# Scatter-added rows of 128 numbers instead of 136, and out-edges counted by one-hot products on TensorE

### Which function is being tuned?

```python
edge_index = jnp.stack([src, dst])          # 106250 edges, sorted by dst; 6250 nodes, rows of 128 float32
h = jnp.maximum(_layernorm(x, axis=-1), 0.0)
x = x + _L0_gnn_ref(h, ...)                 # attention over edges
h = jnp.maximum(_layernorm(x, axis=-1), 0.0)
x = x + _L1_gnn_ref(h, src, dst, ...)       # the layer that the change touches
...
x = x + _L2_gnn_ref(h, ...)                 # a mean for each relation
...
x = x + _L3_gnn_ref(h, ...)                 # attention with edge features

def _L1_gnn_ref(feat, src, dst, W_in, b_in, W_out, b_out, w_ih, w_hh, b_ih, b_hh):
    def _seg_mean(vals, idx, num_nodes):
        s = jax.ops.segment_sum(vals, idx, num_segments=num_nodes)
        cnt = jax.ops.segment_sum(jnp.ones((vals.shape[0],), vals.dtype), idx, num_segments=num_nodes)
        return s / jnp.maximum(cnt, 1.0)[:, None]
    h = feat
    feat_in = h @ W_in.T + b_in
    feat_out = h @ W_out.T + b_out
    a_in = _seg_mean(feat_in[src], dst, N)
    a_out = _seg_mean(feat_out[dst], src, N)
    a = jnp.concatenate((a_in, a_out), axis=1)
    h = _gru_cell(a, h, w_ih, w_hh, b_ih, b_hh)
    return h
```

### Which lines change?

The scattered rows, the eight tables, their zeroing and their read-back go from 136 to 128 numbers a row. The counts are made otherwise: `mean_in` splits each edge's source number into its low seven bits and its block (`src_low`, `src_high`; masked edges get -1), DVE makes one-hot matrices of both in `scatter_out`, and PE adds their products (128x128 by 128x50) over all steps into one PSUM bank, copied out once at the end. ACT no longer writes the count columns. The bank is had by taking two of the four `psE` banks away.

```diff
--- before.py
+++ after.py
@@ -194,6 +194,10 @@
         self.free = self.sb("steps_of_tile", [1, W], I32)
         self.strg = self.sb("target_scores", [P, nb, s.heads0])
         self.ahead = self.big[:, 2 * nb * 136 - W:2 * nb * 136]
+        self.spare = 2 * nb * 136 - 3 * W
+        self.src_low = self.big[:, self.spare:self.spare + W]
+        self.src_high = self.big[:, self.spare + W:self.spare + 2 * W]
+        self.outs = self.sb("out_edges", [P, nb])
         self.sidx = self.sb("scatter_rows", [P, W], I32)
         self.low = self.sb("minus_max", [P, -(-S // 8) + 1])
         self.tops = self.sb("running_max", [1, -(-S // 8) + 1])
@@ -211,7 +215,7 @@
         self.t_h = self.scratch("t_h", (rows, D))
         self.t_rel = self.scratch("t_rel", (rows, s.rels, D))
         self.t_sent = self.scratch("t_sent", (rows, D))
-        self.t_out = [self.scratch(f"t_out{k}", (rows + P, 136)) for k in range(TABLES)]
+        self.t_out = [self.scratch(f"t_out{k}", (rows + P, D)) for k in range(TABLES)]
         self.t_relrow = self.scratch("t_relrow", (W * P,))
         self.t_srcrow = self.scratch("t_srcrow", (W * P,))
 
@@ -1126,7 +1130,7 @@
             selT = at.take([P, G, B * P])
             own = at.take([P, G, B * 8])
             w2 = at.take([P, G, B])
-            nought = at.take([P, 136])
+            nought = at.take([P, D])
             banks = [self.ps(f"{name}_p{j}", c) for j in range(8)]
             psO, psW = (banks[0:4], banks[4:8]) if means else (banks, None)
             block = c.enter_context(nc.Block())
@@ -1148,7 +1152,7 @@
                             act.wait_ge(q["summed"], n * s.steps // (len(pieces) + 1))
                         act.dma_start(self.t_out[k].rearrange("(b p) d -> p b d", p=P)[:, a:b, :],
                                       nought[:].rearrange("p (o d) -> p o d", o=1)
-                                      .broadcast_to([P, b - a, 136])).then_inc(zeroed, 16)
+                                      .broadcast_to([P, b - a, D])).then_inc(zeroed, 16)
                     act.wait_ge(zeroed, 16 * len(pieces))
 
             @block.sync
@@ -1270,6 +1274,7 @@
             dump = at.take([P, 1], F32)
             t = at.take([P, s.steps], F32)
             f = at.take([P, s.steps], F32)
+            whole = at.take([P, s.wide], I32)
             block = c.enter_context(nc.Block())
 
             @block.vector
@@ -1293,27 +1298,37 @@
                 do(v.tensor_tensor(t[:, 0:s.steps], t[:, 0:s.steps], f[:, 0:s.steps], ALU.mult))
                 do(v.tensor_scalar(t[:, 0:s.steps], t[:, 0:s.steps], dump[:, 0:1], None, ALU.add))
                 do(v.tensor_copy(self.sidx[:, 0:s.steps], t[:, 0:s.steps]))
+                W = s.wide
+                do(v.tensor_copy(whole[:], self.srcf[:]))
+                do(v.tensor_single_scalar(whole[:], whole[:], 7, ALU.arith_shift_right))
+                do(v.tensor_copy(self.src_high, whole[:]))
+                do(v.scalar_tensor_tensor(self.src_low, self.src_high, -float(P), self.srcf[:], ALU.mult, ALU.add))
+                do(v.scalar_tensor_tensor(self.src_high, self.src_high, 1.0, self.mask[:], ALU.add, ALU.mult))
+                do(v.tensor_scalar(self.src_high, self.src_high, -1.0, None, ALU.add))
 
     def scatter_out(self):
 
 
         nc, s, go = self.nc, self.s, self.setup_done
-        turns = s.steps // U
-        q = {k: self.sem(f"so_{k}") for k in ("idx", "selT", "same", "taken", "vals", "counts", "joined", "sums")}
+        turns, nb = s.steps // U, s.nb
+        q = {k: self.sem(f"so_{k}") for k in ("idx", "selT", "same", "taken", "vals", "hot", "counted", "joined", "sums")}
         scattered = [self.sem(f"so_scattered{r}") for r in range(U)]
         landed = [self.sem(f"so_landed{h}") for h in range(G)]
         landed_src = [self.sem(f"so_landed_src{h}") for h in range(G)]
         issued = self.sem("so_issued")
         with ExitStack() as c:
-            at = Arena(self.aux, self.big)
+            at = Arena(self.aux, self.big[:, 0:self.spare])
             idx = at.take([P, U], I32)
             relrow = at.take([P, G, B * P])
             srcrow = at.take([P, G, B * P])
             selT = at.take([P, G, B * P])
             same = at.take([P, G, B * P])
-            vals = at.take([P, U, 136])
-            sums = at.take([P, U, 136])
-            psE = [self.ps(f"so_pe{h}", c) for h in range(G)]
+            vals = at.take([P, U, D])
+            sums = at.take([P, U, D])
+            low = at.take([P, 2, B * P])
+            high = at.take([P, 2, B * nb])
+            psE = [self.ps(f"so_pe{h}", c) for h in range(2)]
+            psH = self.ps("so_ph", c)
             psC = [self.ps(f"so_pc{j}", c) for j in range(4)]
             block = c.enter_context(nc.Block())
 
@@ -1353,16 +1368,13 @@
                         k = at.k - at.k % B
                         hold(act, q["taken"], at.n + 1, go)
                         hold(act, q["joined"], at.n + 1 - U, go)
-                        a.activation(vals[:, k:k + B, 0:D], psE[at.k // B][:].rearrange("p (s d) -> p s d", d=D),
+                        a.activation(vals[:, k:k + B, :], psE[at.k // B % 2][:].rearrange("p (s d) -> p s d", d=D),
                                      ACT.Copy).then_inc(q["vals"], B)
-
-                        a.activation(vals[:, k:k + B, D:136], self.spread(self.mask[:, bass.ds(at.n - B + 1, B)], 8),
-                                     ACT.Copy).then_inc(q["counts"], B)
 
                 def joined(at):
                     hold(act, q["joined"], at.n + 1, go)
                     hold(act, scattered[at.k], at.turn * 16, go)
-                    a.activation(sums[:, at.k, :], psC[at.k % 4][:, 0:136], ACT.Copy).then_inc(q["sums"], 1)
+                    a.activation(sums[:, at.k, :], psC[at.k % 4][:, 0:D], ACT.Copy).then_inc(q["sums"], 1)
                 self.steps(act, [(0, taken), (6, joined)])
 
             @block.tensor
@@ -1371,19 +1383,26 @@
                     k = at.k
                     if k % B == 0:
                         hold(pe, q["selT"], at.n + B)
-                        hold(pe, q["vals"], at.n + B - U)
-                    nc.tensor.matmul(psE[k // B][:, (k % B) * D:(k % B + 1) * D], self.matrix(selT, k),
+                        hold(pe, q["vals"], at.n - B)
+                    nc.tensor.matmul(psE[k // B % 2][:, (k % B) * D:(k % B + 1) * D], self.matrix(selT, k),
                                      self.hn[:, bass.ds(b, 1), :], start=True, stop=True).then_inc(q["taken"], 1)
 
                 def join(at):
                     if at.k % B == 0:
                         hold(pe, q["vals"], at.n + B)
-                        hold(pe, q["counts"], at.n + B)
                         hold(pe, q["same"], at.n + B)
                     hold(pe, q["sums"], at.n + 1 - 4)
-                    nc.tensor.matmul(psC[at.k % 4][:, 0:136], self.matrix(same, at.k), vals[:, at.k, :],
+                    nc.tensor.matmul(psC[at.k % 4][:, 0:D], self.matrix(same, at.k), vals[:, at.k, :],
                                      start=True, stop=True).then_inc(q["joined"], 1)
-                self.steps(pe, [(0, take, self.blk), (6, join)])
+
+                def count(at):
+                    h = at.k // B % 2
+                    if at.k % B == 0:
+                        hold(pe, q["hot"], at.n + B)
+                    nc.tensor.matmul(psH[:, 0:nb], self.matrix(low, at.k), self.matrix(high, at.k, nb),
+                                     start=isinstance(at.n, int) and at.n == 0,
+                                     stop=isinstance(at.n, int) and at.n == s.steps - 1).then_inc(q["counted"], 1)
+                self.steps(pe, [(0, take, self.blk), (6, join), (16, count)])
 
             @block.vector
             def _(dve):
@@ -1405,7 +1424,20 @@
                     if at.k % B == B - 1:
                         k = at.k - at.k % B
                         v.tensor_copy(idx[:, k:k + B], self.sidx[:, bass.ds(at.n - B + 1, B)]).then_inc(q["idx"], B)
-                self.steps(dve, [(0, front), (4, back)])
+
+                def hot(at):
+
+                    if at.k % B == 0:
+                        h, cols = at.k // B % 2, bass.ds(at.n, B)
+                        hold(dve, q["counted"], at.n - B)
+                        v.tensor_tensor(low[:, h, :].rearrange("p (s n) -> p s n", n=P), self.four(self.iota[:]),
+                                        self.spread(self.src_low[:, cols], P), ALU.is_equal).then_inc(q["hot"], 2)
+                        v.tensor_tensor(high[:, h, :].rearrange("p (s n) -> p s n", n=nb), self.four(self.iota[:, 0:nb]),
+                                        self.spread(self.src_high[:, cols], nb), ALU.is_equal).then_inc(q["hot"], 2)
+                self.steps(dve, [(0, front), (4, back), (12, hot)])
+                dve.wait_ge(q["counted"], s.steps)
+                v.tensor_copy(self.outs[:], psH[:, 0:nb]).then_inc(q["hot"], 1)
+                dve.wait_ge(q["hot"], s.steps + 1)
 
```

(9 more changed lines are left out.)

### What does the profiler show before the change?

One profiled execution on the slowest core, in us unless ns is written; L12 is line 12 of the kernel. 1 busy time (PEld: TensorE's weight loads), 2 busy tenths in 40 slices (PEclk: granted clock), 3 DMA queues, 4 the chain that ended last, 5 costly groups with the idle time before them and its releaser, 6 DMA issues. The chain is left out here.

```text
span 7441.5 us, 139030 instructions
## 1 busy us (share of the span) xinstructions
PE 5058.4 (68%) x23150; PEld 4563.5 (61%) x23151; DVE 4213.6 (57%) x12924; ACT 1558.1 (21%) x3946; POOL 4765.1 (64%) x4270
## 2 busy tenths in 40 slices
PE   3999999937777765545555517787777856666665
PEld 2988888837777754444444414367777746666664
DVE  7555555565555541111111135666666669999998
ACT  3000000010000012222222204410000036556654
POOL 0776666427777768888888830057777737767664
PEclk9999999955555556656665659865555568888887
DMA  2433333325544446666666670243434435455553
GB/s 65 101 93 87 85 86 87 75 59 136 133 134 135 133 108 109 108 107 109 108 108 108 107 173 7 79 127 102 104 103 103 103 87 138 133 133 134 132 134 90
DMA packets 696730, 793.37 MB, mean 107 GB/s; under 512 B 105824, under 2 KB 464608, under 8 KB 696576
## 3 DMA queue, kind: packets, MB, share of 16 engines
q1 hardware_dynamic: 407344, 472.81, 22.2%
q0 software_dynamic: 235136, 287.46, 21.7%
q10 hardware_dynamic: 54096, 31.69, 1.6%
HBM read 664.67 MB, written 126.85 MB: 106 GB/s over the span
## 5 line engine op out<-in xcount | busy, mean ns | idle before, releaser
L1333 POOL DMA_INDIRECT t_out<-two_sums,aux x880 | 1368.4, 1555 | 301.9 <-issue 175.7
L688 POOL DMA_INDIRECT aux<-t_rel,aux x831 | 839.1, 1010 | 789.2 <-DVE aux L1195 536.2
L716 POOL DMA_INDIRECT two_sums<-t_sent,two_sums x880 | 907.5, 1031 | 465.2 <-issue 344.3
L688 POOL DMA_INDIRECT two_sums<-t_gat,two_sums x831 | 825.9, 994 | 582.9 <-DVE h_norm L987 248.5
L1375 PE MATMUL so_pe<-h_norm,aux 128*128 x1760 | 567.9, 425 | 815.7 <-DVE aux L743 815.7
L688 POOL DMA_INDIRECT aux<-t_h,aux x831 | 815.0, 981 | 433.4 <-DVE aux L1195 176.9
L1375 PEld LDWEIGHTS so_pe<-h_norm,aux 128*128 128x128 f32 x1760 | 466.4, 321 | 873.5 <-issue 873.5
L1170 PE MATMUL in_sum_p<-aux 128*128 x1760 | 687.0, 494 | 353.7 <-POOLq L687 300.2
L1170 PE MATMUL rel_sum_p<-aux 128*128 x1760 | 686.8, 494 | 147.0 <-POOLq L687 87.2
L1407 DVE COPY aux<-scatter_rows 128x4 int32 (+1 forms) x220 | 40.2, 183 | 1296.2 <-DMA t_out<-two_sums,aux 1296.2
L924 PE MATMUL ge_po<-h_norm 128*128 128x136 f32 x1760 | 703.6, 505 | 57.5 <-DVE h_norm L987 54.7
(11 more groups left out here) (290 smaller groups left out, 10926.8 us busy)
## 6 DMA issues: line engine op xcount, KB each, us to landing
two_sums<-t_relrow SPq DMA_DIRECT2D x660, 256.0 KB, 3.6
two_sums<-t_srcrow SPq DMA_DIRECT2D x220, 256.0 KB
aux<-t_relrow SPq DMA_DIRECT2D x220, 256.0 KB
aux<-t_srcrow SPq DMA_DIRECT2D x220, 256.0 KB
h_norm<-in_edge_t SPq DMA_DIRECT2D x880, 64.0 KB
two_sums<-t_out SPq DMA_DIRECT2D x16, 1700.0 KB, 8.1
t_rel<-aux SPq DMA_DIRECT2D x50, 448.0 KB, 2.5
t_out<-two_sums ACTq DMA_DIRECT2D x8, 1768.0 KB
```

The source lines that it names most:

```text
L688: nc.gpsimd.indirect_dma_start(rows[:, r % R, :], None, table, bass.IndirectOffsetOnAxis(idx[:, r:r + 1], 0))\
L716: self.nc.gpsimd.indirect_dma_start(rows[:, at.k % R, :], None, table, bass.IndirectOffsetOnAxis(idx[:, at.k:at.k + 1], 0))\
L1333: nc.gpsimd.indirect_dma_start(self.t_out[r % TABLES], bass.IndirectOffsetOnAxis(idx[:, r:r + 1], 0), sums[:, r, :], None, compute_op=ALU. ...
```

### How fast was the old version?

| what | value |
|---|---|
| time, median of 3 runs | 7448.61 us (7446.85 to 7449.76) |
| time of the profiled execution | 7443.34 us |
| its span in the profile | 7441.5 us |
| granted TensorE clock, mean over the span | 0.718 of full speed |
| busy share: PE, PE weight load, DVE, ACT, POOL | 68%, 61%, 57%, 21%, 64% |
| indirect DMAs of the scatter stage (line 1333), on POOL | 880, busy 1368.4 us, mean 1555 ns |
| idle time of POOL before them | 301.9 us, of which "issue" 175.7 us |
| loads of the tables in `mean_out` | 16 of 1700.0 KB |

### What happened to the run time?

Slower: a run takes 0.96% more time than it did.

The changed kernel takes 7519.52 us (median of 4 runs, 7517.59 to 7522.49) against 7448.71 us for the kernel before in the same comparison: ratio 1.0096, 95% interval 1.0078 to 1.0113, slower by 0.96%. Its profiled execution took 7517.59 us with a span of 7515.7 us, 74.2 us more than the span before.

| stretch | before, us | after, us | difference |
|---|---|---|---|
| start to first scatter | 2724.3 | 2730.6 | +6.4 |
| first to last start of the 880 scatters | 1634.9 | 1707.2 | +72.3 |
| last scatter to first instruction behind `mean_out` | 118.3 | 111.0 | -7.3 |
| from there to the end | 2964.1 | 2966.9 | +2.8 |

What follows compares the result with a forecast made beforehand. The prediction took POOL to bound the scatter stage, unchanged at about 1640 us; +5 us in mean_in and 5.5 us saved in mean_out gave about -1 us, with lighter zeroing -2 us: 7446 us, range 7425 to 7462.

Steps and rivals of the forecast that it cites:

- The stage is bounded by POOL: Scatter stage: 880 indirect DMAs start 1.86 us apart, 1553 ns holding POOL plus 0.31 us issue; stage stays about 1640 us.
- A narrower row does not shorten the instruction: Scatters: 1553 ns expected again with 512-byte rows, as gathers of 136-number and 128-number rows both take 944 ns in the median.
- PE and VectorE have room: Scatter stage: added work is off the path; PE at most 1.39 us a step, DVE 0.32 us plus an estimated 0.23 us.
- Nothing outside POOL stretches the instruction: Scatters: the instruction holds POOL 1553 ns, minimum and median alike, so nothing outside POOL stretches it.
- the steady 1553 ns beside a two-input operation already there: Scatter stage: DVE already ran a two-input operation beside steady 1553 ns scatters, which spoke against POOL standing still.
- that way of losing: Scatter stage: POOL stands still during DVE's new two-input operations, 0.92 us for each of 220 groups, +200 us, 7650 us; slower overall 0.13.
- Six more operations in mean_in: mean_in: six more chained operations over 896 columns, three of 0.62, two of 1.07, one of 0.68 us; +5 us.
- The table loads of mean_out: mean_out: halves follow every 5.88 us and wait for the DMA; 6% fewer bytes save 5.5 us over 16 halves.

### Why was the prediction wrong?

The prediction was 7446 us in a range of 7425 to 7462 us, no change as the likeliest; the kernel took 7519.52 us, slower by 0.96%.

The main cause is that a scatter (GpSimd's indirect DMA of one step) is held up when VectorE is already in a wide operation with two inputs in SBUF at the instant at which it starts. 220 of the 880 scatters, one for each group of four steps, took over 1.6 us where the others took 1.553 us; this excess is 74.2 us (1.7 us before), and the stage of the scatters grew by 72.3 us. The new one-hot operation of 512 columns, often released by the landing of an earlier scatter less than 0.4 us before the next one starts, lay across that start in 194 cases. The excess is the time from the scatter's start to the end of that operation, less 0.125 us, in 215 of the 220 within 0.015 us. With PE's count products removed and the one-hots kept the kernel took 7526.4 us; with the products kept and the one-hots made once, 7474.15 us; with all of the change but rows of 136 numbers, 7529.23 us. And the same instructions with the one-hots ahead of VectorE's wait, not behind it, took 7493.82 us. So it is these operations, and it is where they lie. With the one-hots made once, 126 scatters were still stretched, by 26.9 us in sum: most by the second selection matrix, which the kernel before had too, and 32 of them by something else that stays open.

Point by point, each step of the prediction first:

- The stage is bounded by POOL, at 1553 ns plus 0.31 us a scatter. Right as a bound, in every kernel tried: the stage was 1633.1 us plus the scatters' time above 1553 ns.
- A narrower row does not shorten the instruction, since two gathers of 544 and 512 bytes both took 944 ns. Right: 1553 ns in minimum and median at either width.
- PE and VectorE have room. Right as a sum: PE was busy 1.25 us a step (estimate at most 1.39 us) and VectorE 0.56 us (estimate 0.55 us) of 1.94 us.
- Nothing outside POOL stretches the instruction, as minimum and median are alike. This is the step that failed, and with it the sentence that the steady 1553 ns beside a two-input operation already there spoke against a stall. The maximum of the scatters before was 1988 ns, and gathers with a median of 944 ns went up to 1396 and 1452 ns. The operation already there, the second selection matrix, began 0.46 us into a scatter in the timeline, inside it and not across its start; the 5 scatters of that kernel that had a wide operation across their start were all stretched, and of the other 875 one was. A median taken while the two engines happened not to meet at a start was read as proof that they can't disturb each other.
- The price given to that way of losing, 200 us for a POOL that stands still during all of the new work, was too high: it stands still only from its start to the end of the one operation that is running then, 0.34 us in the mean for the 220 (74.2 / 220), not 0.92 us for each group.
- Six more operations in mean_in, +5 us. Right, 4.9 us.
- The table loads of mean_out save 5.5 us. Right in kind: the stretch became 7.3 us shorter, 5.46 us for a half where it was 5.88. With the rows alone changed it became only 0.8 us shorter (117.5 us against 118.3), so this gain is 1 to 7 us.

The trace of the kernel before had the stall in other stages many times over, and this could be read before the change was made. Of its 3381 gathers on POOL 882 took over 1.0 us, and 872 of these had a VectorE operation across their start whose end less 0.126 us gives the excess over 944 ns within 0.015 us. Not every operation does it. Counted where a VectorE operation began at least 0.1 us ahead of a gather and ended at least 0.15 us behind its start: with two inputs in SBUF 644 of 644 gathers were stretched (32-bit numbers throughout), under the one-input comparison that makes the first selection matrix 203 of 203, with the second input in PSUM 22 of 344, and those by 0.05 to 0.07 us, and under a reduction of 512 columns none of 38. One pair from that timeline (L1828 has both inputs in SBUF, L1821 has one in PSUM, `ae_pz`; both are 0.40 us into their work when the gather starts):

```profile
6509.99 0.68 DVE L1828 TENSOR_TENSOR h_norm<-two_sums,h_norm 128x512 f32<-128x512 f32 x1
6510.39 1.10 POOL L716 DMA_INDIRECT two_sums<-t_sent,two_sums  x1 [0.30 <-issue]
...
6511.39 0.67 DVE L1821 TENSOR_TENSOR two_sums<-two_sums,ae_pz 128x512 f32<-128x512 f32 x1
6511.79 0.94 POOL L716 DMA_INDIRECT two_sums<-t_sent,two_sums  x1 [0.30 <-issue]
```

The page "SBUF — State Buffer" of the Trainium skill, under "Who interferes with whom", says that a VectorE instruction with two SBUF inputs contends with a GpSimd instruction that reads SBUF, and that issue order decides who blocks. The trace agrees for a VectorE operation that is first: the scatter's excess is that operation's end less 0.125 us. Where the scatter is first, the two-input operations were not held: the second selection matrix took 0.67 to 0.69 us when it began more than 0.05 us into a scatter (mean 683 ns after the change, 680 ns before). The one-input operation that makes the first selection matrix was held: in the kernel before it took 0.70 us in the mean and up to 0.84 us in the 60 cases in which it began 0.4 to 0.7 us into a scatter, and 0.49 us between scatters. So the scatter seems to need what they share at more than one point, near its start and again further in, and which VectorE operation is in its way or has to wait depends on that operation's inputs. Why the two-input operations pass freely in the middle is open.

### What carries over to other kernels?

When a stage is bounded by indirect DMAs on GpSimd, look at where wide VectorE operations with two SBUF inputs, and 32-bit comparisons with one, lie against the start of those instructions, not at how busy VectorE is: most of the stall is decided there. An operation released by the landing of a scatter can come in step with the starts, as the one-hots did here. An operation with one input in PSUM hardly stalled a gather here. A maximum far above the median can be the sign of such a stall; find the cases behind it before a median is taken for a constant. An exchange in the order of the same operations (here 26 us) can be tried before work is moved to another engine.

### What did the runs show of the hardware that I had not expected?

- A scatter of 1553 ns is lengthened by a VectorE operation that is already running when it starts, and hardly by a two-input one that begins after it: after the change 206 scatters had a wide operation across their start and 200 of them were stretched, of the other 674 only 20. A one-input comparison that began 1.03 to 1.17 us into a scatter went with a longer one, in 32 of 880 cases with the one-hots made once.
- A gather on POOL (944 ns) was stretched by a running VectorE operation with two inputs in SBUF in 644 of 644 cases, and with one input in PSUM in 22 of 344.
- In `mean_out` the tables of 136 numbers a row are read in packets of one row each, those of 128 in packets of four rows. DMA packets while the tables are read, before and after:

```profile
DMA packets 51456, 27.85 MB, mean 281 GB/s; under 512 B 256, under 2 KB 51456, under 8 KB 51456
```

```profile
DMA packets 13056, 26.22 MB, mean 282 GB/s; under 512 B 256, under 2 KB 256, under 8 KB 13056
```

  A quarter of the packets moved the bytes at the same rate.
- With rows of 512 bytes the scatters landed later, 3.7 to 4.0 us in the median in six kernels against 3.4 us before; with rows of 136 numbers and the one-hots it was 3.6 us. Why is open. It may matter through the waits on landings, from which VectorE goes on to its selections; that these moved onto the starts of scatters by it is not shown.
- With six small copies and comparisons put ahead of each pair of one-hot operations (72 more instructions in VectorE's program), the stage of `att_edges` 1700 us later, which was not changed, had 133 instead of 13 loads of code and took 115 us more. That the one comes from the other is not shown.
